# Four sign sums move from VectorE to GpSimd, and the first tokens are loaded through GpSimd's queue

## Chip, cores and metric

The kernel runs on the 8 cores of one Trainium2 chip. Every core computes 1024 of the 8192 tokens on its own; no core waits for another. The metric is the device time of the slowest core in microseconds (us), median of several executions. It is 1776.6 us before the change.

## What is computed

One layer in float32, D = 2048, H = 8192, cut to its core:

```python
f, i, g = x @ Wf.T, x @ Wi.T, x @ Wg.T
a = sigmoid(f)
h = linear_scan(a, silu(i) * (1 - a))        # h[t] = a[t] * h[t-1] + b[t], along the tokens
xg = h * silu(g)
y = xg * rsqrt(mean(xg ** 2) + 1e-5) * w_norm
x = layernorm(x + y @ Wo.T)
xq = activation_quant(rms_norm(x))           # integers -128..127 per row, times a scale
p = silu(xq @ sign(W_g).T) * (xq @ sign(W_u).T)
out = layernorm(x + p @ sign(W_d).T)
```

## The kernel before

Each engine has one program written out by hand, with semaphores between them (`sync_program`, `tensor_program`, `vector_program`, `scalar_program`). GpSimd has no program.

**Start and units.** The first half of the kernel runs over 16 units e of 128 output columns. A unit is F, I and G in this order: 16 tiles c of tokens (1152 columns: 128 of a warm-up window and 1024 tokens) against the weights WT of the unit. Unit 0 is special: its tokens have yet to come. SyncE issues three constants, then four times a quarter of the weights of unit 0 (L281: Wf, Wi and Wg, 512 columns each, into W0) and four token tiles (L285, from `xt` into XS). ScalarE casts the weights (L872), VectorE casts each token tile into XB (L586), and TensorE does F, I and G of tile c as soon as it is there (L366 to L376). TensorE waits for `s_c0` (weights) and `v_x` (tokens).

**Staged loads.** All later weights come through four staging slots STG of 128x1024 float32, in one fixed order (`STAGED`, `stage`, issued at L298): for unit e + 1 two halves of Wf, two of Wg, two of Wi, and two of Wo for unit e. A slot is loaded again when its cast is done (`v_free` for VectorE's, `s_free` for ScalarE's). VectorE casts Wf and Wi (`cast`, L596), ScalarE casts Wg (L885) and Wo (L896). Between the units stands a chain: ScalarE's tanh of F (L878), then its casts of Wg, then its silu of I (L890); VectorE's A from the tanh (L601), the casts of Wf for the next unit, then the product (L607), the scan (L611) and the casts of Wi. F of unit e + 1 waits for the tanh and for Wf, its I for the silu and for Wi.

**Out projection and quantisation** follow (L413, 8 row tiles), and the first feed-forward matmuls (L484).

**Feed-forward stage.** It runs over i = 0 to 61. Even i is a gate tile pair, odd i an up tile pair; ScalarE makes signs (L913) of four parts of 128x1024 from the staged weights into AP[i % 2]. The 2x2 block product of a pair of weight tiles with the tokens is done in seven products of 8 matmuls instead of eight (L500). For that four sums are needed per i, all on VectorE:

- `s3` (L732): S3 = A0 - A2, after the sign of part 2
- `s1` (L738): S1 = A2 + A3, in place of A2, after the sign of part 3
- `s2` (L743): S2 = S1 - A0, after s1
- `s4` (L750): S4 = A1 - S2, after s2, and after the product that read the old S4

TensorE's order for i is p6 (S2), p2 (A1), p7 of i + 1 (S3), p5 (S1), p1 of i + 1 (A0), p4 (A3), p3 (S4). VectorE runs s1, s2 and s4 of i + 1 at the head of its work for i and s3 of i + 2 near its end. Between them it empties the banks: for odd i, L813 is the product of bank 0 with the gate that `v_c11` stands on, and p1 of i + 1 waits for it; L802 and L819 are products with both inputs in SBUF. Part 1 of i + 2 is signed only after s4 of i (`v_s4`). The banks are seeded and copied by ScalarE (`seed_y` L973, `seed_z` L980, `keep_p7` L986).

After each eight i (`ends_block`) comes a down stage: 256 matmuls (L547) whose results VectorE adds to X2 (L839); there the four sums of i + 2 stand between the additions m = 6, 12, 18 and 24.

Of the kernel before, what the change touches and what calls it, by code (L numbers as in the profile page):

```python
# [7 lines left out]
F32 = mybir.dt.float32  # L8
# [7 lines left out]
D = 2048  # L16
# [8 lines left out]
NW = NH - 2  # L25
# [75 lines left out]
def emptied(load):  # L101

    return STAGED[:load + 1].count(STAGED[load])
# [23 lines left out]
def build_nc():  # L127
# [3 lines left out]
    xn = nc.dram_tensor("xn", [T, D], F32, kind="ExternalInput").ap()  # L131
    wf = nc.dram_tensor("wf", [NC_, 128, D], F32, kind="ExternalInput").ap()
# [12 lines left out]
    with ctx:  # L145
# [37 lines left out]
        def at(name, shape, dtype, offset):  # L183
            return nc.alloc_sbuf_tensor_at(name, shape, dtype, offset=base + offset)
# [41 lines left out]
        W0 = [at(f"W0{j}", [128, D], F32, r2 + 73728 + 8192 * j) for j in range(3)]  # L226
# [48 lines left out]
        def sync_program(sync):  # L275
            sync.dma_start(out=IDB[:], in_=idb_in[:, :]).then_inc(cin, 16)
            sync.dma_start(out=IDF[:], in_=idf_in[:, :]).then_inc(cin, 16)
            sync.dma_start(out=WN[:], in_=wn_in[:, :]).then_inc(cin, 16)
            for q in range(4):
                for j, src in enumerate((wf, wi, wg)):  # L280
                    sync.dma_start(out=W0[j][:, 512 * q:512 * q + 512],  # L281
                                   in_=src[0, :, 512 * q:512 * q + 512]
                                   ).then_inc(w_first[q], 16)
                for c in range(4 * q, 4 * q + 4):
                    sync.dma_start(out=XS[:, c * TW:(c + 1) * TW],  # L285
                                   in_=xt[c]).then_inc(x_in[c], 16)
# [13 lines left out]
            def cols(h):  # L300
                return slice(HALF * h, HALF * h + HALF)

            for e in range(NC_):
                if e + 1 < NC_:
                    for h in range(2):
                        stage(L_F[e + 1, h], wf[e + 1, :, cols(h)])
                    for h in range(2):
                        stage(L_G[e + 1, h], wg[e + 1, :, cols(h)])
                    for h in range(2):
                        stage(L_I[e + 1, h], wi[e + 1, :, cols(h)])  # L310
                for h in range(2):
                    stage(L_WO[e, h], wo[e * 128:(e + 1) * 128, cols(h)])
# [48 lines left out]
            sync.wait_ge(stored, 16 * (NT + 1))  # L361

# [217 lines left out]
        def vector_program(vector):  # L580
# [17 lines left out]

            for e in range(NC_):
                vector.wait_ge(s_th, e + 1)  # L600
                vector.tensor_scalar(A[:], TH[:], 0.5, 0.5, ALU.mult,  # L601
                                     ALU.add).then_inc(v_a, 1)
                if e + 1 < NC_:
                    cast(L_F, e + 1, 0, pe_f)

                vector.wait_ge(s_si, e + 1)
                vector.scalar_tensor_tensor(SI[:], TH[:], 1.0, SI[:], ALU.subtract,  # L607
                                            ALU.mult).then_inc(v_b, 1)
                vector.wait_ge(v_a, e + 1)
                vector.wait_ge(v_b, e + 1)  # L610
                vector.tensor_tensor_scan(HS[:], A[:], SI[:], 0.0, ALU.mult,  # L611
                                          ALU.add).then_inc(v_h, 1)
                if e + 1 < NC_:
                    cast(L_I, e + 1, 1, pe_i)
                vector.wait_ge(s_sg, e + 1)
                vector.wait_ge(v_h, e + 1)
                vector.tensor_mul(
                    y_tiles[:, :, e, :],
                    HS[:, WIN:TW].rearrange("p (n t) -> p n t", n=NT),
                    SG[:].rearrange("p (n t) -> p n t", n=NT)).then_inc(v_xg, 1)  # L620
                vector.wait_ge(s_sq, e + 1)
                if e == 0:
                    vector.tensor_copy(SQ[:], TH[:, 0:T]).then_inc(v_sq, 1)
                else:
                    vector.wait_ge(v_sq, e)
                    vector.tensor_add(SQ[:], SQ[:], TH[:, 0:T]).then_inc(v_sq, 1)
# [102 lines left out]
            def s3(i):  # L729
                a = AP[i % 2]  # L730
                vector.wait_ge(s_free, emptied(L_A[i, 2]))
                vector.tensor_sub(S3[i % 2][:], a[0][:], a[2][:],  # L732
                                  saturate=False).then_inc(v_s3, 1)

            def s1(i):
                a = AP[i % 2]
                vector.wait_ge(s_free, emptied(L_A[i, 3]))
                vector.tensor_add(S1[i % 2][:], a[2][:], a[3][:],  # L738
                                  saturate=False).then_inc(v_s1, 1)

            def s2(i):
                vector.wait_ge(v_s1, i + 1)
                vector.tensor_sub(S2[i % 2][:], S1[i % 2][:], AP[i % 2][0][:],  # L743
                                  saturate=False).then_inc(v_s2, 1)

            def s4(i):
                vector.wait_ge(v_s2, i + 1)
                if i >= 2:
                    vector.wait_ge(pe_p3, i - 1)
                vector.tensor_sub(S4[i % 2][:], AP[i % 2][1][:], S2[i % 2][:],  # L750
                                  saturate=False).then_inc(v_s4, 1)

# [16 lines left out]
            s3(0)  # L769
            s1(0)  # L770
            vector.wait_ge(pe_b12, 1)
            vector.tensor_sub(block(0, 1), block(1, 1), block(0, 1)).then_inc(v_t, 1)  # L772
            s2(0)
            s4(0)
            first(7)
            s3(1)
            s1(1)
            s2(1)
            s4(1)

            for i in range(NW):
# [3 lines left out]
                if i >= 1 and i + 1 < NW and not ends_block(i - 1):  # L785
                    s1(i + 1)
                    s2(i + 1)
                    s4(i + 1)
                if i % 2 == 0:
                    vector.wait_ge(pe_p2, i + 1)  # L790
                    vector.wait_ge(s_silu, gates)
                    vector.tensor_mul(TG[0][:], bank(0), RB_[0]).then_inc(v_c11, 1)  # L792
# [10 lines left out]
                    if i + 2 < NW:  # L803
                        s3(i + 2)
# [3 lines left out]
                else:  # L808
# [17 lines left out]
                    if i + 2 < NW and not ends_block(i):  # L826
                        s3(i + 2)
# [6 lines left out]
                for m in range(32):  # L834
# [7 lines left out]
                    if i + 2 < NW:  # L842
                        if m == 6:
                            s3(i + 2)
                        if m == 12:
                            s1(i + 2)
                        if m == 18:
                            s2(i + 2)
                        if m == 24:
                            s4(i + 2)  # L850
# [15 lines left out]
        def scalar_program(scalar):  # L866
            scalar.preload_act_table_set("silu_and_others")
            scalar.wait_ge(cin, 48)
            for q in range(4):
                scalar.wait_ge(w_first[q], 48)  # L870
                for j in range(3):
                    scalar.copy(WT[0][j][:, 512 * q:512 * q + 512],  # L872
                                W0[j][:, 512 * q:512 * q + 512]).then_inc(s_c0, 1)
# [181 lines left out]
        with nc.Block() as blk:  # L1055
            blk.sync(sync_program)
            blk.tensor(tensor_program)
            blk.vector(vector_program)
            blk.scalar(scalar_program)
# [44 lines left out]
```

## Time and profile before

| | us |
|---|---|
| median of 3 runs (1776.56 to 1777.38) | 1776.6 |
| profiled execution, its own time | 1776.13 |
| its span, core 5, the slowest | 1774.6 |
| spans of cores 0 to 7 | 1767.5, 1773.4, 1772.0, 1766.5, 1768.9, 1774.6, 1766.6, 1773.5 |
| TensorE busy | 1718.8 |
| VectorE busy | 1018.1 |
| ScalarE busy | 751.0 |
| GpSimd busy | 0.2 |

The span runs from the first to the last instruction of a core; the time has the launch around it too. PE is TensorE's matmul, PEld its weight load, DVE VectorE, ACT ScalarE, POOL GpSimd, SPq SyncE's queue. The busy time of matmuls is modelled and they overlap, so a product of 8 matmuls shows 1.89 us in a row while the next begins 1.73 us after it. The mean granted clock of TensorE is 0.99 of full speed on all cores. "A <- B" in a row of waits means that A stood idle until B was done.

### The profile page before, as it was taken

To read this page: it belongs to the slowest core of one execution; us is meant where nothing else is said; L and a number is where in the kernel's file an instruction comes from. 1 tells how busy PE (TensorE), PEld (TensorE's weight loads), DVE (VectorE), ACT (ScalarE), POOL (GpSimd) and SP (SyncE) were. 2 spreads that over 40 slices of the span, in tenths; PEclk is the share of its full clock that TensorE was granted. 3 is DMA by queue.
4 is the path that set the end of the run, shared out by engine and by line. 5 is a ranking of instruction groups with operands and counts; after the bars stand their busy time and mean duration, and the time that the engine had idled before them with its cause. 6 is when DMAs were issued, how large, how long until landed. Compare 5 with 4: busy or idle time off the path is not lost.

```text
span 1774.6 us, 24541 instructions; the slowest of 8 cores (1766.5 to 1774.6 us)
## 1 busy us (share of the span) xinstructions
PE 1718.8 (97%) x8368; PEld 794.6 (45%) x8368; DVE 1018.1 (57%) x1275; ACT 751.0 (42%) x905; POOL 0.2 (0%) x4
## 2 busy tenths in 40 slices
PE   3899999999999999999999999999999999999997
PEld 1344444444444444444444444444444444444443
DVE  1343344435887754665575566566557556755677
ACT  1333333332346632660562275066237507614733
POOL 0000000000000000000000000000000000000000
PEclk9899999999999999999999999999999999999999
DMA  8665555551345842770584287067338607824723
GB/s 225 209 223 187 183 186 187 186 174 60 99 151 158 279 133 60 237 244 30 177 262 131 72 247 252 1 215 244 110 95 255 220 1 236 261 74 137 241 88 152
DMA packets 81049, 296.36 MB, mean 167 GB/s; under 512 B 9248, under 2 KB 9376, under 8 KB 80032
## 3 DMA queue, kind: packets, MB, share of 16 engines
q1 hardware_dynamic: 80928, 294.79, 52.9%
q8 instruction: 70, 1.15, 0.3%
q14 instruction: 51, 0.42, 0.1%
HBM read 286.37 MB, written 8.39 MB: 166 GB/s over the span
## 4 chain that ended last, share of the span: by engine, by line
PE 82%; DMA 6%; DVE 4%; issue 3%; ACT 2%; SPq 2%; DVEq 0%; ACTq 0%
PE PS L500 32%; PE PS L547 22%; PE PS L413 6%; PE PS L370 6%; PE PS L368 6%; PE PS L376 3%; PE PS L374 3%; DMA STG<-fu 3%; DMA STG<-fg 2%; ACT A L913 2%; PE PS L366 2%; PE PS L484 1%; DMA XS<-xt 1%; DVE X L839 1%; SPq L285 1%
## 5 line engine op out<-in xcount | busy, mean ns | idle before, releaser
L547 PE MATMUL PS<-WD,P 128*128 128x512 fp8e4 x2048 | 443.9, 379 | 1.3 <-issue 0.2
L547 PEld LDWEIGHTS PS<-WD,P 128*128 128x128 bf16 x2048 | 199.6, 98 | 245.7 <-issue 6.9
L839 DVE SCALAR_TENSOR_TENSOR X<-PS,RS,X 128x512 f32<-128x512 f32 x256 | 191.7, 749 | 193.7 <-PE PS L547 193.2
L913 ACT ACTIVATE A<-STG 128x1024 fp8e4<-128x1024 f32 x256 | 265.5, 1049 | 59.9 <-DMA STG<-fu 31.7
L500 PE MATMUL PS<-XQ,A 128*128 128x512 f16 x992 | 234.3, 379 | 6.4 <-DVE P L813 6.4
L500 PE MATMUL PS<-XQ,S 128*128 128x512 f16 x992 | 234.3, 379 | 0.3 <-DVE XQ L772 0.3
L500 PE MATMUL PS<-BT,A 128*128 128x512 f16 x992 | 234.2, 379 | 0.0
L980 ACT COPY PS<-PS 128x512 f32<-128x512 f32 x62 | 35.6, 575 | 404.1 <-PE PS L500 404.1
L370 PE MATMUL PS<-XB,WT 128*128 128x512 bf16 x512 | 198.8, 388 | 0.0
L368 PE MATMUL PS<-XB,WT 128*128 128x512 bf16 x512 | 198.7, 388 | 0.0
L500 PEld LDWEIGHTS PS<-XQ,A 128*128 128x128 fp8e4 x992 | 96.2, 98 | 125.9 <-issue 11.7
L500 PEld LDWEIGHTS PS<-XQ,S 128*128 128x128 fp8e4 x992 | 97.0, 98 | 117.6 <-issue 0.8
L500 PEld LDWEIGHTS PS<-BT,A 128*128 128x128 fp8e4 x992 | 97.1, 98 | 117.0 <-issue 0.4
L366 PE MATMUL PS<-XB,WT 128*128 128x128 bf16 x512 | 113.8, 222 | 34.9 <-DVE XB L586 32.2
L913 ACT ACTIVATE WD<-STG 128x1024 fp8e4<-128x1024 f32 x128 | 134.6, 1055 | 21.7 <-DMA STG<-fd 21.6
L500 PE MATMUL PS<-BT,S 128*128 128x512 f16 x496 | 117.2, 379 | 0.2 <-ACT PS L973 0.2
L958 ACT ACTIVATE GT<-TG 128x512 f16<-128x512 f32 x124 | 75.8, 622 | 86.9 <-DVE TG L792 73.5
L413 PE MATMUL PS<-WO,Y 128*128 128x512 bf16 x512 | 111.8, 379 | 0.0
L374 PE MATMUL PS<-XB,WT 128*128 128x512 bf16 x256 | 98.8, 386 | 0.0
L376 PE MATMUL PS<-XB,WT 128*128 128x512 bf16 x256 | 98.7, 385 | 0.0
L366 PEld LDWEIGHTS PS<-XB,WT 128*128 128x128 bf16 x512 | 51.0, 100 | 99.4 <-issue 41.8
L738 DVE TENSOR_TENSOR A<-A,A 128x1024 fp8e4<-128x1024 fp8e4 x62 | 75.6, 1219 | 12.5 <-ACT A L913 12.3
(91 smaller groups left out, 1380.7 us busy)
## 6 DMA issues: line engine op xcount, KB each, us to landing
STG<-fg SPq DMA_DIRECT2D x128, 512.0 KB, 5.6
STG<-fu SPq DMA_DIRECT2D x128, 512.0 KB, 5.8
STG<-fd SPq DMA_DIRECT2D x128, 512.0 KB, 5.7
STG<-wo SPq DMA_DIRECT2D x32, 512.0 KB, 7.8
STG<-wf SPq DMA_DIRECT2D x30, 512.0 KB, 6.5
STG<-wg SPq DMA_DIRECT2D x30, 512.0 KB, 8.2
STG<-wi SPq DMA_DIRECT2D x30, 512.0 KB, 5.9
XS<-xt SPq DMA_DIRECT2D x16, 576.0 KB, 20.1
```

The lines of the kernel that those rows point to most:

```text
L366: tensor.matmul(ps[:, 0:WIN], lhsT, xb(c, 0, WIN), start=(c == 0), stop=(c == NC_ - 1))
L368: tensor.matmul(ps[:, WIN:WIN + 512], lhsT, xb(c, WIN, 512), start=(c == 0), stop=(c == NC_ - 1))
L370: return tensor.matmul(ps[:, WIN + 512:TW], lhsT, xb(c, WIN + 512, 512), start=(c == 0), stop=(c == NC_ - 1))
L374: tensor.matmul(PG[:, 0:512], lhsT, xb(c, WIN, 512), start=(c == 0), stop=(c == NC_ - 1))
L376: return tensor.matmul(PG[:, 512:1024], lhsT, xb(c, WIN + 512, 512), start=(c == 0), stop=(c == NC_ - 1))
L413: return tensor.matmul(bank(n % 5), y_tiles[:, t, c, :], WO[:, c * D + 512 * o:c * D + 512 * o + 512], start=(c == 0), stop=(c == NC_ - 1))
L500: mm = tensor.matmul(bank(into), tile(weights, c), moving[:, :, c, :], start=(first and c == 0), stop=(c == 7), skip_group_check=True)
L547: return tensor.matmul(bank(5 + m % 3), P[:, k * T + 128 * t:k * T + 128 * t + 128], WD[:, k * D + 512 * o:k * D + 512 * o + 512], start=( ...
L738: vector.tensor_add(S1[i % 2][:], a[2][:], a[3][:], saturate=False).then_inc(v_s1, 1)
L839: vector.scalar_tensor_tensor(x2_part(t, o), bank(5 + m % 3), RS[:, t:t + 1], x2_part(t, o), ALU.mult, ALU.add).then_inc(v_acc, 1)
L913: scalar.activation(dst, STG[load % SLOTS][:], AF.Sign, saturate=False).then_inc(s_free, 1)
L958: scalar.activation(dst[:], src[:], AF.Silu).then_inc(s_silu, 1)
```

## The change

All first-unit weights are laid out by the host as four blocks `w0` of 128x1536 (one quarter each of Wf, Wi and Wg side by side), so a quarter is one transfer, and SyncE issues these four ahead of the constants. The 16 token tiles go out on GpSimd's queue. SyncE holds the staged loads of Wf of unit 1 until token tile 11 has landed, and those of Wg until tile 15 has. VectorE casts Wf of unit 1 ahead of the loop over the units instead of after the A of unit 0. ScalarE waits for the constants after the casts of W0. The four sums of every i stand in a program of GpSimd, in the order s3, s1, s2, s4, with the same waits as before; VectorE's program has them no longer. VectorE gets one wait, for its own `v_p21`, which program order met before.

```diff
+            for q in range(4):
+                sync.dma_start(out=W0[q][:], in_=w0[q]).then_inc(w_first[q], 16)
             sync.dma_start(out=IDB[:], in_=idb_in[:, :]).then_inc(cin, 16)
...
-            for q in range(4):
-                for j, src in enumerate((wf, wi, wg)):
-                    sync.dma_start(out=W0[j][:, 512 * q:512 * q + 512],
-                                   in_=src[0, :, 512 * q:512 * q + 512]
-                                   ).then_inc(w_first[q], 16)
-                for c in range(4 * q, 4 * q + 4):
-                    sync.dma_start(out=XS[:, c * TW:(c + 1) * TW],
-                                   in_=xt[c]).then_inc(x_in[c], 16)
...
             for e in range(NC_):
                 if e + 1 < NC_:
+                    if e == 0:
+                        sync.wait_ge(x_in[NC_ - 5], 16)
                     for h in range(2):
                         stage(L_F[e + 1, h], wf[e + 1, :, cols(h)])
+                    if e == 0:
+                        sync.wait_ge(x_in[NC_ - 1], 16)
                     for h in range(2):
                         stage(L_G[e + 1, h], wg[e + 1, :, cols(h)])
...
+        def gpsimd_program(gpsimd):
+            for c in range(NC_):
+                gpsimd.dma_start(out=XS[:, c * TW:(c + 1) * TW], in_=xt[c]).then_inc(x_in[c], 16)
+            def s3(i):
+                a = AP[i % 2]
+                gpsimd.wait_ge(s_free, emptied(L_A[i, 2]))
+                gpsimd.tensor_sub(S3[i % 2][:], a[0][:], a[2][:],
+                                  saturate=False).then_inc(v_s3, 1)
+            def s1(i):
+                a = AP[i % 2]
+                gpsimd.wait_ge(s_free, emptied(L_A[i, 3]))
+                gpsimd.tensor_add(S1[i % 2][:], a[2][:], a[3][:],
+                                  saturate=False).then_inc(v_s1, 1)
+            def s2(i):
+                gpsimd.wait_ge(v_s1, i + 1)
+                gpsimd.tensor_sub(S2[i % 2][:], S1[i % 2][:], AP[i % 2][0][:],
+                                  saturate=False).then_inc(v_s2, 1)
+            def s4(i):
+                gpsimd.wait_ge(v_s2, i + 1)
+                if i >= 2:
+                    gpsimd.wait_ge(pe_p3, i - 1)
+                gpsimd.tensor_sub(S4[i % 2][:], AP[i % 2][1][:], S2[i % 2][:],
+                                  saturate=False).then_inc(v_s4, 1)
+            for i in range(NW):
+                s3(i)
+                s1(i)
+                s2(i)
+                s4(i)
...
+            cast(L_F, 1, 0, pe_f)
             for e in range(NC_):
                 vector.wait_ge(s_th, e + 1)
                 vector.tensor_scalar(A[:], TH[:], 0.5, 0.5, ALU.mult,
                                      ALU.add).then_inc(v_a, 1)
-                if e + 1 < NC_:
+                if 1 <= e < NC_ - 1:
                     cast(L_F, e + 1, 0, pe_f)
...
                     vector.wait_ge(s_silu, gates)
+                    if i >= 2:
+                        vector.wait_ge(v_p21, i // 2)
                     vector.tensor_mul(TG[0][:], bank(0), RB_[0]).then_inc(v_c11, 1)
...
-            scalar.wait_ge(cin, 48)
             for q in range(4):
-                scalar.wait_ge(w_first[q], 48)
+                scalar.wait_ge(w_first[q], 16)
                 for j in range(3):
                     scalar.copy(WT[0][j][:, 512 * q:512 * q + 512],
-                                W0[j][:, 512 * q:512 * q + 512]).then_inc(s_c0, 1)
+                                W0[q][:, 512 * j:512 * j + 512]).then_inc(s_c0, 1)
+            scalar.wait_ge(cin, 48)
```

The calls of s1 to s4 in VectorE's program (at the head of i, near its end, and between the additions of a down stage) and their definitions there are gone.

## Rows read from the trace of the kernel before

**Rows 1.** The page: the span, and busy time of each engine.

```profile
span 1774.6 us, 24541 instructions; the slowest of 8 cores (1766.5 to 1774.6 us)
...
PE 1718.8 (97%) x8368; PEld 794.6 (45%) x8368; DVE 1018.1 (57%) x1275; ACT 751.0 (42%) x905; POOL 0.2 (0%) x4
```

**Rows 2.** Waits of TensorE on core 5: for whom, us in total, times, longest us.

```profile
PE PS L366 <- DVE XB L586: 32.2, 4, 18.0
PE PS L500 <- DVE P L813: 6.4, 9, 1.1
...
PE PS L366 <- DVE WT L596: 2.6, 1, 2.6
```

**Rows 3.** The same view for core 7.

```profile
PE PS L500 <- DVE P L813: 4.5, 6, 1.2
```

**Rows 4.** Windows: stretch, us, busy PE, PEld, DVE, ACT, POOL, granted clock, DMA share, GB/s.

```profile
4.00:12.00 8.00, 0.00 (x0) 0.00 (x0) 0.00 (x0) 0.00 (x0) 0.00 (x0) 1.00 0.86 133
12.00:52.00 40.00, 23.38 (x86) 9.80 (x87) 9.12 (x12) 4.97 (x9) 0.00 (x0) 0.83 0.94 275
52.00:60.00 8.00, 4.39 (x20) 1.77 (x19) 1.77 (x3) 1.66 (x3) 0.00 (x0) 0.87 0.60 218
...
68.00:72.00 4.00, 4.00 (x15) 1.71 (x15) 3.29 (x2) 0.50 (x1) 0.00 (x0) 0.57 0.60 136
```

**Rows 5.** Timeline of SyncE's queue: start, us, instruction.

```profile
2.44 0.43 SPq L281 DMA_DIRECT2D W<-wf  x1
...
3.86 7.64 SPq L285 DMA_DIRECT2D XS<-xt  x4
```

**Rows 6.** Timeline of TensorE, end of unit 0 and start of unit 1.

```profile
64.90 0.38 PE L376 MATMUL PS<-XB,WT 128*128 128x512 bf16 x1
67.91 0.22 PE L366 MATMUL PS<-XB,WT 128*128 128x128 bf16 x1 [2.63 <-DVE WT L596]
```

**Rows 7.** Timeline of VectorE, same place.

```profile
61.14 0.76 DVE L586 CAST XB<-XS 128x1152 bf16<-128x1152 f32 x1 [0.63 <-DMA XS<-xt]
...
66.37 1.29 DVE L596 CAST WT<-STG 128x1024 bf16<-128x1024 f32 x2
...
70.07 2.56 DVE L611 TENSOR_TENSOR_SCAN HS<-A,SI 128x1152 bf16<-128x1152 f32 x1
73.15 0.69 DVE L596 CAST WT<-STG 128x1024 bf16<-128x1024 f32 x1 [0.52 <-DMA STG<-wi]
```

**Rows 8.** Timeline of ScalarE, same place.

```profile
67.37 1.13 ACT L890 ACTIVATE SI<-PS 128x1152 f32<-128x1152 f32 x1
```

**Rows 9.** The staged loads of the first 80 us (tile STG): issue to landing.

```profile
DMA to landing us min/median/max: 5.9/8.1/19.7
```

**Rows 10.** Groups of VectorE by shape, 530 to 1710 us: busy, mean ns, idle before.

```profile
L738 DVE TENSOR_TENSOR A<-A,A 128x1024 fp8e4<-128x1024 fp8e4 x62 | 75.6, 1219 | 12.5 <-ACT A L913 12.3
...
L802 DVE TENSOR_TENSOR TG<-TG,RB 128x512 f32<-128x512 f32 x31 | 21.5, 693 | 3.2
```

**Rows 11.** Timeline of TensorE in the steady feed-forward stage, one product a row.

```profile
1050.97 1.89 PE L500 MATMUL PS<-BT,S 128*128 128x512 f16 x8
...
1054.42 1.89 PE L500 MATMUL PS<-XQ,S 128*128 128x512 f16 x8
...
1063.05 1.89 PE L500 MATMUL PS<-BT,S 128*128 128x512 f16 x8
```

**Rows 12.** Timeline of ScalarE, same stretch: two of the four signs of one i.

```profile
1047.34 1.06 ACT L913 ACTIVATE A<-STG 128x1024 fp8e4<-128x1024 f32 x1 [0.24 <-DMA STG<-fu]
...
1050.24 1.06 ACT L913 ACTIVATE A<-STG 128x1024 fp8e4<-128x1024 f32 x1 [0.17 <-DMA STG<-fu]
```

**Rows 13.** Timeline of VectorE: a sum that comes late, and the P product behind it.

```profile
759.39 1.22 DVE L738 TENSOR_TENSOR A<-A,A 128x1024 fp8e4<-128x1024 fp8e4 x1 [1.65 <-ACT A L913]
...
763.26 0.68 DVE L813 TENSOR_TENSOR P<-GT,PS 128x512 bf16<-128x512 f16 x1
```

**Rows 14.** Timeline of TensorE: the product that waits for it.

```profile
764.09 1.89 PE L500 MATMUL PS<-XQ,A 128*128 128x512 f16 x8 [1.11 <-DVE P L813]
```

More of the change, by code:

```diff
@@ L131, in build_nc @@
     xn = nc.dram_tensor("xn", [T, D], F32, kind="ExternalInput").ap()
+    w0 = nc.dram_tensor("w0", [4, 128, 1536], F32, kind="ExternalInput").ap()
     wf = nc.dram_tensor("wf", [NC_, 128, D], F32, kind="ExternalInput").ap()
@@ L225, in build_nc @@
         XS = at("XS", [128, NC_ * TW], F32, r2)
-        W0 = [at(f"W0{j}", [128, D], F32, r2 + 73728 + 8192 * j) for j in range(3)]
+        W0 = [at(f"W0{q}", [128, 1536], F32, r2 + 73728 + 6144 * q) for q in range(4)]
         Y = at("Y", [128, NT * D], BF16, r2)
@@ L727, in first @@
                                       bank(UNIT_BANK[n])).then_inc(v_fp, 1)
[L729 to L751, printed above, removed]
             vector.wait_ge(s_rb, 4)
@@ L768, in vector_program @@
             first(6)
-            s3(0)
-            s1(0)
             vector.wait_ge(pe_b12, 1)
             vector.tensor_sub(block(0, 1), block(1, 1), block(0, 1)).then_inc(v_t, 1)
-            s2(0)
-            s4(0)
             first(7)
[L776 to L779, printed above, removed]
             for i in range(NW):
@@ L784, in vector_program @@
                 r7 = R7[i % 2]
[L785 to L788, printed above, removed]
                 if i % 2 == 0:
@@ L802, in vector_program @@
                     vector.tensor_mul(TG[0][:], TG[0][:], RB_[0]).then_inc(v_g21, 1)
-                    if i + 2 < NW:
-                        s3(i + 2)
                     vector.wait_ge(pe_p3, i + 1)
@@ L825, in vector_program @@
                                       TG[0][:]).then_inc(v_p21, 1)
-                    if i + 2 < NW and not ends_block(i):
-                        s3(i + 2)
                     vector.wait_ge(pe_p3, i + 1)
@@ L841, in vector_program @@
                         ALU.mult, ALU.add).then_inc(v_acc, 1)
[L842 to L850, printed above, removed]
                     if last:
@@ L1056, in build_nc @@
             blk.sync(sync_program)
+            blk.gpsimd(gpsimd_program)
             blk.tensor(tensor_program)
@@ L1092 @@
         idf=np.eye(128, dtype=np.float32))
+    shared["w0"] = np.ascontiguousarray(
+        np.stack([shared[n][0].reshape(128, 4, 512) for n in ("wf", "wi", "wg")], axis=2)
+        .transpose(1, 0, 2, 3).reshape(4, 128, 1536))
     in_maps = []
```

## The prediction

> **What bounds the kernel now.** The page comes first: TensorE is busy for 1718.8 of 1774.6 us, while VectorE has 57% and GpSimd nothing [rows 1]. So at most 56 us can be won without touching the matmuls, and I look only for places where TensorE stands still. The view of waits, narrowed to TensorE, lists them [rows 2]: 32.2 us in four gaps behind the casts of the token tiles (L586, before and inside unit 0), 2.6 us once behind the cast of the next unit's weights (L596), and 6.4 us in nine small gaps (the longest 1.1 us) behind L813, the VectorE product that empties bank 0 in the odd i. Core 5 is the slowest core; core 7, nearly as slow, has 4.5 us of the last kind [rows 3]. The windows show why the first kind exists [rows 4]: from 12 to 52 us the DMA engines are 0.94 busy at 275 GB/s, from 4 to 12 us 0.86 busy at only 133 GB/s, and TensorE runs at a granted clock of 0.83 on average, between its levels of 1.2 and 2.4 GHz. Unit 0 therefore ends when the bytes are there, not when the arithmetic is done. The rest (unit 1 to the out projection, the down products) has no wait that the change touches.
>
> **The change at the start.** Before, SyncE issues three constants, then weights and tokens by turns; the first weight transfer goes out at 2.44 us [rows 5]. Unit 0 needs 4 x 0.79 MB of weights and 16 x 0.59 MB of tokens, 12.58 MB. Behind it the staged weights of unit 1 already run: 0.09 MB by 4 us (an estimate), 8 us at 133, 40 at 275 and 8 at 218 GB/s make 13.9 MB by 60 us [rows 4], and the last token tile is cast from 61.14 to 61.90 us [rows 7].
> After it, tokens leave on GpSimd's queue and weights on SyncE's, both from about 1.0 us, 1.4 us earlier. The last token tile now has to share with 12.58 MB only the two halves of WF of unit 1 (1.05 MB), which SyncE lets go once the twelfth tile has landed; WG waits for the sixteenth. 13.63 MB less the 12.16 MB of the first 52 us, at 218 to 275 GB/s, is 5.3 to 6.7 us: 57.3 to 58.8 us on the old curve, 55.9 to 57.4 with the head start. I take 57. If the slow 4 to 12 us were a fault of the one queue and went at 275 GB/s too, 4 us more would go: 53. That is the far end.
> TensorE ended unit 0 at 65.28 us [rows 6], 4.1 us after the start of the last cast, so now at about 61.2. Unit 1 began at 67.91, held 2.63 us by the cast of WF [rows 6], which stood behind the tanh and A (66.37 us, two casts in 1.29) [rows 7]. The change puts that cast directly behind the token casts, done by 57.9 + 1.3 = 59.2 us, so unit 1 may begin as soon as the tanh has emptied its bank, some 0.4 us after the last matmul: 61.6. Gain so far 67.9 - 61.6 = 6.3 us.
> What is late next: WG. Its loads are issued at 57 instead of 45 us. ScalarE casts them ahead of the silu of unit 0, and behind that silu stand VectorE's product, the scan (2.56 us) and the casts of WI. From the silu at 67.37 us [rows 8] to the end of two casts of WI took 67.37 to 72.63 plus 2 x 0.69, or 6.6 us, WI's own landing left out [rows 7]. Staged loads there land after 5.9 us at the least and 8.1 in the median [rows 9]. With 8.1 WG is there at 65.1, cast by 67.1, WI ready at 73.7; with 5.9, 71.5. TensorE wants WI at the end of F of unit 1: 16 tiles x 0.49 us, 7.8 us, plus about 1.8 if the clock again starts low (0.57 from 68 to 72 us [rows 4]), so 69.4 to 71.2. The new wait lies between 0 and 4.3 us; 1.5 is my value, as the nearer end of both pairs meets at about zero and less is in flight than before. Net 4.8 us; bounds 2 and 10.
> The constants move behind the weights: they are 0.1 MB and are needed late, nothing. One weight transfer with 6 KB rows instead of three with 2 KB rows, nothing that I can see in 0.94 busy engines.
> What GpSimd takes to issue a tile has no row. SyncE takes 0.43 us where it is not held and 7.64 for four where it is [rows 5]; both are under the 2.1 us in which 0.59 MB moves at 275 GB/s. I cost it at nothing; the rival below has the other case.
>
> **The change in the feed-forward stage.** It takes four sums per i off VectorE, 62 times: 4 x 1.22 = 4.9 us of each 12.08 us [rows 10, 11]. VectorE is not the bound there, so this is worth only what L813 is held. The pattern: the sign of the fourth part lands late, S1, S2 and S4 follow on VectorE from 759.39, L813 behind them ends at 763.94, and the product of TensorE that wants bank 0 begins at 764.09 after 1.11 us of idleness [rows 13, 14]. With the sums elsewhere L813 waits only for its own product. The 6.4 us can go. But these gaps come from late transfers, and a late sign still holds other things, so I take 4.5; bounds 0 and 6.4.
> What GpSimd needs for a sum, X, also has no row. The bounds: 1.22 us, what VectorE needs for the same sum [rows 10], and 2.28 us, the dearest VectorE row per element (the scan, 2.56 us for 1152 columns [rows 7], scaled to 1024). I take the upper end, since it is the one against the change.
> Who waits for a sum: S3 is ready for its sum at the end of the sign at 1048.40 and wanted at 1054.42, 6.0 us later; S1 and S2 may begin at 1051.30 and S2 is wanted at 1063.05, 11.75 us later [rows 11, 12]. With 2.28 us S3 is 3.7 us early and S2 7.2 us. GpSimd's four sums take 9.1 of 12.08 us. A sign that is 2 us late is covered. The signs' own waits on S4 come later than that. In the 55 us of each down stage GpSimd only catches up. So nothing is added.
> The Trainium skill speaks against this move: the page GPSIMD Engine Reference, section Performance versus the Vector engine, has a two-input add of 2048 fp32 columns at 4497 ns on GpSimd against 2293 on VectorE. Halved for 1024 columns that is an estimate of 2.25 us; by it the sums stay hidden and the total is the one below. No row of this trace shows it.
> VectorE keeps two products per i with both inputs in SBUF, 0.69 us each [rows 10]. If they and a sum exclude each other, GpSimd needs 9.1 + 1.4 = 10.5 us, still under 12.08, and VectorE, left with some 4 us of work, has room for two waits of 2.28.
> That such an exclusion exists is what the Trainium skill says (SBUF - State Buffer, section SBUF: two separate sides: the shared pair of ports is an exclusive lock). It moves the point at which the second rival decides.
>
> **Sum.** The profiled execution took 1776.13 us, its span 1774.6. 1776.13 - 4.8 - 4.5 = 1766.8; it lies 0.5 under the median, so 1767.
>
> **The rivals.**
> 1. One gain is missing: late transfers hold TensorE elsewhere, or the WG wait eats the start. 1772 us either way, about on the line of 0.2%. For it: the DMA engines are 0.94 busy at the start. Against: the WF wait and L813 are queue order, not bytes. 0.16.
> 2. Sums too dear, slower. From X = 12.08 / 4 = 3.02 us on (2.67 with the exclusion), GpSimd falls behind in each block of eight i. At 3.4 us: 7 x 1.5 = 10.5 us of backlog less 2.6 of slack for S3 is 7.9 us a block, for 7.75 blocks 61 us: 1776.6 - 4.8 + 61 = 1833. Against: it is a third over the upper bound. 0.12.
> 3. GpSimd feeds tokens too slowly. With g us a tile the last one lands at 3 + 16 g. At 3.75 the start gains nothing (1772), at 4.0 the whole change nothing (1776), at 5 it loses 20 us (1792). 0.12, half of it slower.
> The forecast itself has 0.60, its own range 1759 to 1771.
>
> **How the numbers follow.** A measurement here tells 0.2%, 3.6 us, from no change. Faster: 0.60 + 0.10 of the first rival = 0.70. Same: 0.06 of the first and 0.06 of the third, 0.12. Slower: 0.12 + 0.06 = 0.18. The low end is the start's and the stage's full gain without WG wait, 1776 - 10 - 6.4 = 1759 or so; the high end 1780 takes in the first rival and the mild third, and leaves out 0.16.
>
> **What would show it.** Last token cast near 57 us; unit 1 begun near 61.6; a wait of TensorE on WI (L596's line) of 0 to 4 us in unit 1; no wait on L813's line; GpSimd rows of the sums spaced under 3 us, S3's product never waiting for GpSimd. The forecast is wrong if TensorE waits for GpSimd in the stage, or if the token casts stand further apart than 2.1 us at the end, WF's share aside.

## The result, and the profile after

The changed kernel took 1757.6 and 1758.0 us (runs in which one die or both were held at a lower clock are left out), the profiled execution 1757.56. The ratio to the kernel before is 0.9896 (95% interval 0.9879 to 0.9912), 18.5 us less. The forecast was 1767 us, in a range from 1759: right in sign, about half the size, and the result lies just below the range.

The page of the changed kernel:

```profile
span 1756.0 us, 24513 instructions; the slowest of 8 cores (1749.7 to 1756.0 us)
...
PE 1709.2 (97%) x8316; PEld 792.3 (45%) x8368; DVE 744.1 (42%) x1027; ACT 760.7 (43%) x905; POOL 514.2 (29%) x268
```

The span lost 18.6 us (core 5 before, core 2 now) [rows 1]; GpSimd is busy for 514 us, VectorE for 274 us less. The view of waits for TensorE, in the same form as [rows 2]:

```profile
PE PS L403 <- DVE XB L623: 21.7, 9, 14.8
PE PS L403 <- DVE WT L633: 4.5, 1, 4.5
...
PE PS L537 <- POOL S L384: 2.2, 1, 2.2
PE PS L537 <- DVE XQ L784: 0.6, 1, 0.6
PE PS L537 <- POOL S L373: 0.5, 1, 0.5
PE PS L403 <- ACT TH L869: 0.5, 1, 0.5
```

The 6.4 us behind the odd product of bank 0 are gone. The waits for token casts (L623 now) fell from 32.2 to 21.7 us. The wait for a weight cast (L633) is longer, 4.5 in place of 2.6 us, and it stands in another place, as is seen below. The two small waits for sums of GpSimd are new, and so is the 0.5 us for the tanh; the one for VectorE's product over XQ (L784, L772 before) is 0.6 us in place of 0.3. All waits of the view together fell by 12.0 us, from 44.6 to 32.6. The rest of the 18.6 us is TensorE's own time, and part of it is clock. The windows, as in [rows 4]:

```profile
4.00:12.00 8.00, 0.00 (x0) 0.00 (x0) 0.00 (x0) 2.19 (x5) 6.05 (x12) 1.00 1.01 267
12.00:52.00 40.00, 29.56 (x129) 11.91 (x132) 13.81 (x19) 5.56 (x10) 0.00 (x0) 1.00 0.90 289
...
60.00:64.00 4.00, 0.00 (x0) 0.00 (x0) 3.74 (x3) 2.27 (x3) 0.00 (x0) 1.00 0.42 170
64.00:68.00 4.00, 3.91 (x15) 1.73 (x16) 1.25 (x2) 1.99 (x3) 0.00 (x0) 0.62 0.80 146
68.00:72.00 4.00, 3.95 (x24) 2.11 (x24) 2.10 (x4) 1.13 (x1) 0.00 (x0) 0.96 0.94 374
```

From 4 to 12 us the DMA engines now move 267 GB/s in place of 133, and from 12 to 52 us 289 in place of 275, and the granted clock of TensorE there is 1.00 in place of 0.83. That is the first surprise. The second is the window from 60 to 64 us, where TensorE does nothing. The timelines of VectorE and ScalarE at the hand-over from unit 0 to unit 1, at the place of [rows 7, 8]:

```profile
48.67 0.76 DVE L623 CAST XB<-XS 128x1152 bf16<-128x1152 f32 x1 [3.42 <-DMA XS<-xt]
49.34 1.29 DVE L633 CAST WT<-STG 128x1024 bf16<-128x1024 f32 x2
...
58.63 1.36 DVE L645 SCALAR_TENSOR_TENSOR SI<-TH,SI 128x1152 f32<-128x1152 f32 x1 [6.31 <-ACT SI L881]
60.09 2.56 DVE L649 TENSOR_TENSOR_SCAN HS<-A,SI 128x1152 bf16<-128x1152 f32 x1
62.56 1.27 DVE L633 CAST WT<-STG 128x1024 bf16<-128x1024 f32 x2
```

```profile
55.20 1.04 ACT L876 CAST WT<-STG 128x1024 bf16<-128x1024 f32 x1 [3.75 <-DMA STG<-wg]
...
57.40 1.12 ACT L881 ACTIVATE SI<-PS 128x1152 f32<-128x1152 f32 x1
```

And SyncE's issue of WG, and TensorE at the place of [rows 6]:

```profile
48.64 0.80 SPq L294 DMA_DIRECT2D STG<-wg  x2
```

```profile
50.77 0.38 PE L413 MATMUL PS<-XB,WT 128*128 128x512 bf16 x1
51.60 0.22 PE L403 MATMUL PS<-XB,WT 128*128 128x128 bf16 x1 [0.45 <-ACT TH L869]
...
64.09 0.22 PE L403 MATMUL PS<-XB,WT 128*128 128x128 bf16 x1 [4.54 <-DVE WT L633]
```

The last token cast starts at 48.67 us, 12.5 earlier; WF of unit 1 is cast right behind it; unit 1 begins at 51.60 in place of 67.91. Of these 16.3 us, 12.5 are the earlier token, 1.7 the shorter way from its cast to the end of unit 0 (2.5 us in place of 4.1), and 2.2 the wait before unit 1 (0.45 in place of 2.63). Then WG lands late (ScalarE stood 3.75 us for it), the silu comes at 57.40, the product, the scan and the casts of WI follow, and TensorE stands 4.54 us before I of unit 1. The last tanh of the first half begins 11.6 us earlier than before (392.8 to 381.2 us), and from the first down matmul to the last it is 1118.1 in place of 1125.3 us, 7.2 less. Between these two stretches 0.2 us is lost, so 18.6 in all.

The sums on GpSimd:

```profile
L373 POOL TENSOR_TENSOR S<-A,A 128x1024 fp8e4<-128x1024 fp8e4 x62 | 129.3, 2085 | 1046.9 <-ACT A L904 1046.9
L379 POOL TENSOR_TENSOR A<-A,A 128x1024 fp8e4<-128x1024 fp8e4 x62 | 127.8, 2061 | 90.8 <-ACT A L904 90.8
L384 POOL TENSOR_TENSOR S<-A,A 128x1024 fp8e4<-128x1024 fp8e4 x62 | 124.3, 2005 | 8.9
```

A sum takes 2.00 to 2.09 us against 1.22 on VectorE [rows 10].

### The profile page after: what moved, and what is told of

The parts are those of the page before. It is cut to its first block, busy times and chain, and to the rows that moved or that the text cites. A ratio compares the mean times of both kernels' runs of the same rounds, so it can differ in the third digit from the quotient of the medians.

```text
span 1756.0 us, 24513 instructions; the slowest of 8 cores (1749.7 to 1756.0 us)
## 1 busy us (share of the span) xinstructions
PE 1709.2 (97%) x8316; PEld 792.3 (45%) x8368; DVE 744.1 (42%) x1027; ACT 760.7 (43%) x905; POOL 514.2 (29%) x268
## 4 chain that ended last, share of the span: by engine, by line
PE 91%; DMA 3%; DVE 2%; issue 2%; POOL 1%; ACT 1%; DVEq 0%; SPq 0%; ACTq 0%; POOLq 0%
PE PS L537 42%; PE PS L584 22%; PE PS L450 6%; PE PS L407 6%; PE PS L405 5%; PE PS L413 3%; PE PS L411 3%; DMA XS<-xt 2%; PE PS L403 1%; DVE X L839 1%; PE PS L521 1%; POOL XS L367 0%; DMA STG<-wg 0%; DMA STG<-fg 0%; DVE ST L846 0%
## 5 line engine op out<-in xcount | busy, mean ns | idle before, releaser
L373 POOL TENSOR_TENSOR S<-A,A 128x1024 fp8e4<-128x1024 fp8e4 x62 | 129.3, 2085 | 1046.9 <-ACT A L904 1046.9
L407 PE MATMUL PS<-XB,WT 128*128 128x512 bf16 x512 | 197.0, 385 | 1.6
L405 PE MATMUL PS<-XB,WT 128*128 128x512 bf16 x481 | 185.2, 385 | 0.0
L379 POOL TENSOR_TENSOR A<-A,A 128x1024 fp8e4<-128x1024 fp8e4 x62 | 127.8, 2061 | 90.8 <-ACT A L904 90.8
L403 PE MATMUL PS<-XB,WT 128*128 128x128 bf16 x512 | 113.1, 221 | 26.9 <-DVE XB L623 21.7
L391 POOL TENSOR_TENSOR S<-A,S 128x1024 fp8e4<-128x1024 fp8e4 x62 | 124.3, 2005 | 12.8 <-POOL S L384 12.5
L384 POOL TENSOR_TENSOR S<-A,A 128x1024 fp8e4<-128x1024 fp8e4 x62 | 124.3, 2005 | 8.9
```

Of the source, the lines that this page charges most:

```text
L373: gpsimd.tensor_sub(S3[i % 2][:], a[0][:], a[2][:], saturate=False).then_inc(v_s3, 1)
L379: gpsimd.tensor_add(S1[i % 2][:], a[2][:], a[3][:], saturate=False).then_inc(v_s1, 1)
L384: gpsimd.tensor_sub(S2[i % 2][:], S1[i % 2][:], AP[i % 2][0][:], saturate=False).then_inc(v_s2, 1)
L391: gpsimd.tensor_sub(S4[i % 2][:], AP[i % 2][1][:], S2[i % 2][:], saturate=False).then_inc(v_s4, 1)
L403: tensor.matmul(ps[:, 0:WIN], lhsT, xb(c, 0, WIN), start=(c == 0), stop=(c == NC_ - 1))
L405: tensor.matmul(ps[:, WIN:WIN + 512], lhsT, xb(c, WIN, 512), start=(c == 0), stop=(c == NC_ - 1))
```

## The experiments

**Each half alone.** `a_sums_only` is the kernel before with only the sums moved (the functions s1 to s4 and their calls go from VectorE's program to GpSimd's, as in the change); `b_start_only` is the changed kernel with them back on VectorE, where GpSimd keeps only the token transfers.

```diff
+        def gpsimd_program(gpsimd):
...
+            for i in range(NW):
+                s3(i)
+                s1(i)
+                s2(i)
+                s4(i)
...
-            def s3(i):
-                a = AP[i % 2]
-                vector.wait_ge(s_free, emptied(L_A[i, 2]))
...
```

```diff
-            for i in range(NW):
-                s3(i)
-                s1(i)
-                s2(i)
-                s4(i)
...
+            def s3(i):
+                a = AP[i % 2]
+                vector.wait_ge(s_free, emptied(L_A[i, 2]))
...
```

> The kernel before with the four sums on GpSimd and nothing else. Theory: the two halves of the change add up; the feed-forward stage gave 7.2 us (first down matmul to last down matmul: 1125.3 us before, 1118.1 after), so 1776.8 - 7.2 = about 1769.5 us, the start as before (last token cast at 61 us), no wait of TensorE on L813's line. Rival: the stage gained only because the start was shifted (late transfers fall elsewhere); then 1773 us or more and waits on the products of bank 0 remain.

> The changed kernel with the four sums back on VectorE: only the start is new. Theory: the start alone gives the 11.6 us by which the last tanh of the first half came earlier, 1776.8 - 11.6 = about 1765 us; the small waits of TensorE on the odd bank-0 product return (4 to 6 us). Rival: the start's gain is partly lost without GpSimd's sums, 1768 us or more.

Sums alone: 1769.5 and 1769.8 us, beside 1776.0 to 1776.8 of the kernel before, so 6.7 us less by two runs; the view of waits has no line for the odd bank-0 product, and the start is as it was. Start alone: 1764.1 to 1766.5 us, ratio 0.9936 (0.9916 to 0.9955); the small gaps are back:

```profile
PE PS L508 <- DVE P L822: 6.4, 8, 1.2
PE PS L374 <- DVE WT L604: 4.4, 1, 4.4
```

The halves add up: 6.7 and 11.4 make 18.1 of 18.5 us.

**What made the tokens come early: the rows of the weights, or the queue.** `c_narrow_rows` is the changed kernel with the old transfers of the weights, `d_one_queue` has the tokens back on SyncE.

```diff
-                sync.dma_start(out=W0[q][:], in_=w0[q]).then_inc(w_first[q], 16)
+                for j, src in enumerate((wf, wi, wg)):
+                    sync.dma_start(out=W0[q][:, 512 * j:512 * j + 512],
+                                   in_=src[0, :, 512 * q:512 * q + 512]
+                                   ).then_inc(w_first[q], 16)
```

```diff
                 sync.dma_start(out=W0[q][:], in_=w0[q]).then_inc(w_first[q], 16)
+                for c in range(4 * q, 4 * q + 4):
+                    sync.dma_start(out=XS[:, c * TW:(c + 1) * TW],
+                                   in_=xt[c]).then_inc(x_in[c], 16)
...
-            for c in range(NC_):
-                gpsimd.dma_start(out=XS[:, c * TW:(c + 1) * TW], in_=xt[c]).then_inc(x_in[c], 16)
```

> The changed kernel, but each weight quarter of unit 0 as three transfers with rows of 2 KB (as before) in place of one with rows of 6 KB; still first on SyncE's queue, tokens on GpSimd's. Theory R (the slow first 12 us of before came from the narrow rows): DMA from 4 to 12 us falls from 267 towards 133 to 180 GB/s, the last token cast moves from 48.7 to 51 to 53 us, time 1760 to 1762 us. Theory Q (it came from the single queue): 4 to 12 us stays above 240 GB/s, last cast near 49 us, 1758 us.

> The changed kernel with the tokens back on SyncE's queue: a weight quarter (one transfer, 6 KB rows), four token tiles, and so on, constants behind; holds, early cast and sums as in the changed kernel. Theory Q (one queue is slow): DMA from 4 to 12 us 130 to 180 GB/s, last token cast 52 us or later, 1760 us or more. Theory R (rows): 4 to 12 us stays above 240 GB/s and the last token cast stays near 49 us, 1758 us.

Windows of the narrow rows, then of the one queue:

```profile
4.00:12.00 8.00, 0.00 (x0) 0.00 (x0) 0.00 (x0) 0.00 (x0) 6.08 (x12) 1.00 0.85 183
12.00:52.00 40.00, 21.25 (x83) 8.32 (x84) 9.12 (x12) 6.63 (x12) 0.00 (x0) 0.88 0.90 264
```

```profile
4.00:12.00 8.00, 2.10 (x7) 0.93 (x8) 1.52 (x2) 1.66 (x3) 0.00 (x0) 1.00 0.99 280
12.00:52.00 40.00, 29.46 (x137) 12.36 (x136) 12.69 (x17) 6.10 (x10) 0.00 (x0) 0.91 0.95 296
```

With the old weight transfers the rate falls to 183 and 264 GB/s, the last token cast moves to 58.35 us and the time to 1766.9 to 1769.7 us, ratio 0.9955 (0.9938 to 0.9972). That is more than the expectation allowed for (53 us, 1762): hardly a microsecond is left of what the new start gave, as the sums alone take 1769.5. With one queue it stays at 280 and 296 GB/s, and the time is 1755.3 to 1757.5 us, ratio 0.9888 (0.9871 to 0.9905), no worse than two queues; its last token cast even starts earlier, at 45.87 us. The other cores agree: from 4 to 12 us the kernel before has 133 to 183 GB/s, the kernel with the old weight transfers 172 to 203, the changed kernel 263 to 297, and the one queue 268 to 281. So the second queue is not what helped. The Trainium skill says as much (DMA: Bandwidth & Descriptors, section Issuing engines are not separate DMA queues: a second issuing engine only saves the time to issue), and this pair agrees.

**Length of a row, or distance between rows.** Both kernels keep three transfers a quarter with rows of 2 KB. `i_narrow_close` lays the rows of each transfer back to back; `m_pitch9k` leaves them as far apart as before but for a pad of 1 KB (256 numbers behind the 2048 of a row). The edits are against `c_narrow_rows`.

```diff
-    w0 = nc.dram_tensor("w0", [4, 128, 1536], F32, kind="ExternalInput").ap()
+    w0 = nc.dram_tensor("w0", [12, 128, 512], F32, kind="ExternalInput").ap()
...
-                for j, src in enumerate((wf, wi, wg)):
+                for j in range(3):
...
-                                   in_=src[0, :, 512 * q:512 * q + 512]
-                                   ).then_inc(w_first[q], 16)
+                                   in_=w0[3 * q + j]).then_inc(w_first[q], 16)
```

```diff
-    w0 = nc.dram_tensor("w0", [4, 128, 1536], F32, kind="ExternalInput").ap()
+    w0 = nc.dram_tensor("w0", [3, 128, 2304], F32, kind="ExternalInput").ap()
...
-                for j, src in enumerate((wf, wi, wg)):
+                for j in range(3):
...
-                                   in_=src[0, :, 512 * q:512 * q + 512]
+                                   in_=w0[j, :, 512 * q:512 * q + 512]
```

> The changed kernel with each weight quarter as three transfers with rows of 2 KB, but each transfer's 128 rows lie back to back in memory (256 KB in one piece) in place of 8 KB apart. Theory R1 (the length of a row is what costs): like the narrow-row kernel, last token cast 56 to 58 us, 1767 us. Theory R2 (the distance of 8 KB between rows costs, not their length): last token cast 48 to 50 us, DMA from 4 to 12 us above 240 GB/s, 1758 us.

> As the narrow-row kernel (three transfers a quarter, rows of 2 KB, tokens on GpSimd's queue), but the rows of the source lie 9 KB apart in place of 8 KB (each row of 2048 numbers is padded by 256). Theory P (the distance of 8 KB itself costs, as many rows of one transfer then fall on the same part of the memory): last token cast 48 to 51 us, 1758 to 1761 us. Theory G (any gap between short rows costs): last token cast 56 to 58 us, 1767 us.

Windows of the rows back to back, then of those 9 KB apart:

```profile
4.00:12.00 8.00, 0.00 (x0) 0.00 (x0) 0.76 (x1) 0.00 (x0) 6.11 (x12) 1.00 0.99 254
```

```profile
4.00:12.00 8.00, 0.00 (x0) 0.00 (x0) 0.76 (x1) 0.00 (x0) 6.59 (x12) 1.00 0.96 271
12.00:52.00 40.00, 27.36 (x135) 11.49 (x136) 13.36 (x18) 7.77 (x13) 0.00 (x0) 1.00 0.90 291
```

254 and 271 GB/s; the last token cast at 49.4 and 48.1 us on the slowest core; 1757.9 to 1760.4 us (0.9897, 0.9882 to 0.9913) and 1757.6 to 1759.1 us (0.9907, 0.9892 to 0.9921). So neither rows of 2 KB nor three transfers a quarter cost anything by themselves. What costs is how they lie in the old layout, rows of 2 KB exactly 8 KB apart in three tensors, and a layout padded by 1 KB cures it. Two things change with the pad: the distance of the rows, and where the three matrices, now in one tensor, lie to each other. Whether the rows of one transfer or those of the three read side by side get into each other's way was not told apart. The distance of 8 KB alone is not enough: the staged loads read rows of 4 KB, 8 KB apart, out of the same tensors, and from 68 to 72 us of the changed kernel, with such loads under way, 374 GB/s were moved (the last row of the windows above). The Trainium skill tells of an effect of row distance (DMA: Bandwidth & Descriptors, section Latency and other measured facts: copies of HBM tensors fall to about half at row pitches of 4 and 8 MiB, and a pad of 4 KiB restores them). Whether the effect here, at 8 KB, has the same cause is not shown.

**How much of the start is the layout.** `n_blocks_only` is the kernel before with nothing but the four blocks of weights, `o_blocks_sums` the same with the sums on GpSimd, by the edit of `a_sums_only`.

```diff
-                for j, src in enumerate((wf, wi, wg)):
-                    sync.dma_start(out=W0[j][:, 512 * q:512 * q + 512],
-                                   in_=src[0, :, 512 * q:512 * q + 512]
-                                   ).then_inc(w_first[q], 16)
+                sync.dma_start(out=W0[q][:], in_=w0[q]).then_inc(w_first[q], 16)
```

> The kernel before, with only the weights of unit 0 laid out as four blocks of 128x1536 and read with one transfer a quarter; queue, order, constants in front, the place of the cast of WF and the sums are as before. Theory (the layout in memory is what made the start shorter): DMA from 4 to 12 us about 270 GB/s, last token cast near 47 to 49 us in place of 61, time 1776.7 less 12 to 14 us for the tokens and no gain from an early cast of WF: 1763 to 1766 us, the whole start effect. Rival (order, holds or the second queue carry a good part): last token cast 53 us or later, 1769 us or more.

> The kernel before with two edits: the weights of unit 0 in four blocks, and the four sums on GpSimd. Left out of the change are the second queue, the holds, the early cast of WF and the constants' new place. Theory: the two edits carry the whole gain and add up, 14 + 7 = 21 us, about 0.988 of the kernel before (1753 to 1756 us); the parts left out gave nothing. Rival: the second queue, the holds and the early cast carry a part, 0.9896 (the changed kernel) or more.

Windows and waits for TensorE of `n_blocks_only`:

```profile
4.00:12.00 8.00, 0.82 (x3) 0.39 (x4) 0.76 (x1) 1.66 (x3) 0.00 (x0) 1.00 0.91 279
12.00:52.00 40.00, 29.05 (x126) 11.87 (x124) 12.73 (x18) 7.35 (x12) 0.00 (x0) 0.87 0.95 310
```

```profile
PE PS L498 <- DVE P L811: 5.6, 7, 1.2
...
PE PS L364 <- DVE WT L594: 2.6, 1, 2.6
```

The layout alone gives 1758.8 to 1762.6 us, ratio 0.9921 (0.9907 to 0.9936), some 14 us and at least what the whole new start gave (0.9936): last token cast at 45.6 us, and WF's 2.6 us wait is still there while the WI wait isn't. With the sums, 1753.1 to 1754.6 us, ratio 0.9881 (0.9863 to 0.9899). So two edits carry the whole gain. The second queue, the holds, the early cast of WF and the place of the constants together gave nothing that shows, and perhaps cost 2 to 4 us; the intervals overlap, so that cost isn't shown.

**The new wait in unit 1.** `f_wi_early` is the changed kernel with VectorE's casts of WI for unit 1 ahead of the product of unit 0; `l_no_holds_wi` does that in `d_one_queue` and takes the two holds on SyncE out as well (the second diff).

```diff
+                if e == 0:
+                    cast(L_I, 1, 1, pe_i)
...
-                if e + 1 < NC_:
+                if 1 <= e < NC_ - 1:
                     cast(L_I, e + 1, 1, pe_i)
```

```diff
-                    if e == 0:
-                        sync.wait_ge(x_in[NC_ - 5], 16)
...
-                    if e == 0:
-                        sync.wait_ge(x_in[NC_ - 1], 16)
```

> The changed kernel with VectorE's casts of WI for unit 1 moved ahead of the product and the scan of unit 0. Theory (the 3 to 4.5 us that TensorE waits in unit 1 on the slow cores is queue order on VectorE behind ScalarE's silu, which is late because WG lands late): the wait shrinks to under 1 us, time about 1757.7 - 3.5 = 1754 us. Rival (WI itself lands too late, or the silu is what F's successor waits for anyway): the wait stays above 3 us, 1757 to 1758 us.

> One queue (as the kernel with the tokens back on SyncE's), no holds on WF and WG of unit 1, VectorE's casts of WI for unit 1 ahead of the product of unit 0. Theory: the two steps that gained by themselves (one queue 1755 to 1757, WI early 1754) add up, 1751 to 1753 us. Rival: without the holds the loads of WF and WG share with the last tokens and take back what they give, 1755 us or more.

The waits for TensorE in `f_wi_early`:

```profile
PE PS L403 <- DVE XB L623: 24.5, 10, 14.5
...
PE PS L403 <- DVE WT L633: 1.7, 1, 1.7
```

Its VectorE at the first of the two casts of WI:

```profile
58.74 0.69 DVE L633 CAST WT<-STG 128x1024 bf16<-128x1024 f32 x1 [6.64 <-DMA STG<-wi]
```

The wait shrank from 4.5 to 1.7 us, not to under 1 as expected, so most of it was queue order on VectorE; what is left is WI itself, for whose transfer VectorE now waits. The time is 1753.5 to 1755.0 us, some 3 us less than the change; the ratio, 0.9869 (0.9848 to 0.9890), has an interval that overlaps with that of the change. The last kernel has the lowest times of all, 1750.9 to 1752.4 us, but its own runs of before were lower too, and its ratio is 0.9870 (0.9850 to 0.9889), the same as that of `f_wi_early`. It is faster than the kernel before; that it beats the change is likely and not shown. On its slowest core TensorE still waits 18.6 us for token casts and 2.9 for one weight cast.

**How near GpSimd is to the path.** `g_six_sums` and `h_seven_sums` do the first sum of every i two or three times more, into scratch that nothing reads (range(2) is range(3) in the one with seven).

```diff
+                for k in range(2):
+                    gpsimd.tensor_sub(DUM[k][:], a[0][:], a[2][:], saturate=False)
```

> The changed kernel with two more sums per i on GpSimd (the first one done again, into scratch that nothing reads). A sum shows 2.0 to 2.1 us, so six are 12.3 us in a period of 12.08. By the working of the prediction's second rival the backlog is at most 7 x 0.2 = 1.5 us a block, under the slack of 4 us: no change, 1757 to 1760 us. Rival (GpSimd's sums are closer to the path than they look, or their real spacing is dearer than their rows): 1765 us or more.

> As the one with six, with three more sums per i: seven are 14.3 us in 12.08. By the same working 7 x 2.2 = 15.6 us of backlog less about 4 us of slack is 11.6 us a block, for 7.75 blocks 90 us: about 1847 us, with TensorE waiting for GpSimd. Rival (GpSimd overlaps its sums, so that their spacing is less than 2.0 us): under 1800 us.

Six took 1771.0 to 1773.3 us, 14 more than the change, not the 0 to 2 expected; seven took 1875.3 and 1875.9 us, 28 beyond what was expected. The missing part shows in the timeline of GpSimd in the kernel with seven:

```profile
1098.65 2.45 POOL L382 TENSOR_TENSOR A<-A,A 128x1024 fp8e4<-128x1024 fp8e4 x1
1101.25 2.40 POOL L387 TENSOR_TENSOR S<-A,A 128x1024 fp8e4<-128x1024 fp8e4 x1
1103.85 2.00 POOL L394 TENSOR_TENSOR S<-A,S 128x1024 fp8e4<-128x1024 fp8e4 x1 [0.20 <-POOL S L387]
...
1113.67 2.00 POOL L382 TENSOR_TENSOR A<-A,A 128x1024 fp8e4<-128x1024 fp8e4 x1
```

From L382 to the next L382 it is 15.0 us for seven sums, 2.15 each: 0.15 to 0.2 us between dependent sums, and some rows of 2.4. With 2.15 the working of the second rival gives for six 7 x (12.9 - 12.08) - 4 = 1.7 us a block and 13.5 in all. That the total comes near the measured 14 is luck, for the loss lies elsewhere. With six, the first down matmul starts 8.9 us later than in the changed kernel (636.4 against 627.5 us), and from there to the last one only 5.6 us are lost, 0.8 in each of seven blocks. More than half of the 8.9 is one wait in the first i, where the two extra sums stand ahead of S1 and S2:

```profile
559.42 3.44 PE L540 MATMUL PS<-BT,S 128*128 128x512 f16 x8 [5.94 <-POOL S L387]
```

With seven, 20.4 us are lost before the first down matmul and 98 after it, 14 a block, where the working gives 16.8 a block and 130 in all (118 measured). And VectorE pays as well. Its groups in the kernel with six:

```profile
L829 DVE TENSOR_TENSOR P<-GT,TG 128x512 bf16<-128x512 f16 x31 | 45.8, 1478 | 3.2
L824 DVE TENSOR_TENSOR P<-GT,TG 128x512 bf16<-128x512 f16 x31 | 41.6, 1343 | 3.6 <-DVE TG L822 0.5
L804 DVE TENSOR_TENSOR TG<-TG,RB 128x512 f32<-128x512 f32 x31 | 40.8, 1316 | 3.2
L809 DVE TENSOR_TENSOR TG<-TG,RB 128x512 f32<-128x512 f32 x31 | 40.4, 1303 | 3.2
...
L827 DVE TENSOR_TENSOR TG<-PS,R 128x512 f32<-128x512 f32 x31 | 21.4, 692 | 33.4 <-PE PS L540 33.3
```

All four products with two inputs in SBUF take 1303 to 1478 ns in place of 693 [rows 10]; a product with an input in PSUM stays at 692. In the changed kernel, where GpSimd's four sums of 2.15 us leave it idle for 3.5 of 12.08 us, they show 692 to 811. This is the exclusion the Trainium skill tells of (SBUF — State Buffer, section SBUF: two separate sides), and the trace agrees, in both directions: the sums show 2.4 us in some rows in place of 2.0.

## Why the prediction was off

- **What bounds the kernel**: held in the main. The gain came out of the places that were listed, though not all of it as waits: those of the view fell by 12.0 of 18.6 us. With the tokens there earlier, TensorE also kept its higher clock in unit 0 (1.00 in place of 0.83 from 12 to 52 us), which the prediction did not price.
- **The landing of the last token: the step that failed.** I had it at 57 us, with 53 as the far end, by moving the old bytes-over-time curve by 1.4 us. It was 48.6. The sentence that was wrong is that one transfer with long rows in place of three with short ones gives "nothing that I can see in 0.94 busy engines". The engines were busy and slow: 0.86 busy at 133 GB/s was in the rows, and I named it as a possible fault of the queue, where it was the layout of the weights. The runs: 133 and 183 GB/s with the old layout on the one queue and the other, 254 to 280 with any other layout.
- **The start of unit 1**: 0.4 us after the last matmul as worked out (0.45 measured). TensorE also ended unit 0 only 2.5 us after the start of the last cast, not 4.1. With the token 8.3 us ahead of the forecast, that brings 51.6 in place of 61.6 us.
- **The wait on WI**: the mechanism and its chain were as described (WG issued at 48.64 behind the last token, silu, scan, WI), the size 4.5 us on the slowest core in place of 1.5, a little beyond my upper bound of 4.3. F of unit 1 took 8.0 us (7.8 in that bound), and WI was ready 15.2 us after the issue of WG, between my 14.5 and 16.7. But unit 1 began 3.0 us after that issue, where the prediction has 4.6 (57 to 61.6), because unit 0 ended sooner behind its last token. On the other cores the wait was 0.8 to 4.1 us. Net start: 11.6 in place of 4.8 us, beyond the bound of 10.
- **The feed-forward stage**: 7.2 in place of 4.5 us. I had taken less than the 6.4 because late signs would hold something else. They did not: from the first down matmul on, the view has no wait of TensorE left. Before, it had 5.7 us there (0.8 of the 6.4 lies ahead of it), so 1.5 of the 7.2 us stand in no row of the view, and their cause stays open.
- **The price of a sum**: 2.00 to 2.09 us, within 1.22 and 2.28. "So nothing is added" was right for the steady stage and wrong for its first i, which has no lead: there the sums follow late signs, S2 costs TensorE 2.2 us, S3 0.5, and VectorE's product over XQ (L784), with both inputs in SBUF, takes 3.76 us beside a sum of GpSimd in place of 2.28, and costs 0.6 in place of 0.3. That is 3.0 us that the prediction left out. Little of it shows in the total, because the 64 matmuls ahead of the first product took 15.7 us in the kernel before, at a granted clock of 0.89, and now took 14.0 at 1.00; no run tells why the clock differs there. The sums, and the row of L784:

```profile
545.72 2.00 POOL L373 TENSOR_TENSOR S<-A,A 128x1024 fp8e4<-128x1024 fp8e4 x1 [535.67 <-ACT A L904]
547.69 4.05 POOL L379 TENSOR_TENSOR A<-A,A 128x1024 fp8e4<-128x1024 fp8e4 x1
551.88 2.00 POOL L384 TENSOR_TENSOR S<-A,A 128x1024 fp8e4<-128x1024 fp8e4 x1
```

```profile
L784 DVE TENSOR_TENSOR XQ<-XQ 128x4096 f16<-128x4096 f16 x1 | 3.8, 3758 | 1.0 <-PE PS L521 1.0
```

- **Rivals**: the first (a gain missing) is refuted by the two halves. The second (sums too dear) did not come: the sums follow each other every 2.15 us, under the 2.67 and 3.02 that were told. Its working gives the size of the loss with seven sums (130 for 118) but has no term for the first i, where the loss of six sums mainly lies. The third (tokens fed slowly by GpSimd) did not come: it issued all 16 in 8.5 us. That the second queue does nothing was in none of them, though it is what the runs show. The prediction had a fault of the one queue as its far end, and even that was 4 us short.

The misses on the token, the end of unit 0 and the stage (8.3, 1.6 and 2.7 us) had one sign, and only the WI wait (3.0) and the first i went the other way, so the forecast came to about half of the gain. The term that did it is the layout, put at nothing and worth some 14 us by itself.

## What to carry to other kernels

A DMA engine that is nearly all busy at half the bytes per second of the rest of the trace need not be at its limit: ask first how its source rows lie in memory, and try a pad or blocks before another queue. When a change bundles a layout, a queue and an order, price each by its own row; here two of six edits carried everything. And when work moves to an engine with slower units, look at the first round, where nothing has a lead, not only at the steady one.

## What was not expected of the hardware

With 2 KB rows that lie 8 KB apart in three tensors, the DMA engines moved 133 GB/s from 4 to 12 us on one queue and 183 on two (0.86 and 0.85 busy); with the same rows 9 KB apart in one tensor it was 271 (0.96 busy). GpSimd's sums and VectorE's products with two SBUF inputs hold each other up: products of 0.69 us take 1.3 to 1.5 when GpSimd has six sums in a period of 12.08 us, and one of 2.28 us took 3.76 while GpSimd's sum beside it took 4.05 for 2.0.
